# Down product of the paged experts with tokens as rows, its bias moved to the sort stage, and a new order of keys and statistics there

### What is the reference?

```python
# layer 0 feed forward: 15 routed experts (top 3) and one shared, F = 128, D = 128
scores = softmax(xt @ gate_w.T)
topk_w, topk_idx = top_k(scores, 3)
topk_w = topk_w / (sum(topk_w) + 1e-20)
comb = zeros((T, E)).at[arange(T)[:, None], topk_idx].add(topk_w)
h = einsum('td,efd->etf', xt, fc1_w) + fc1_b[:, None, :]
xh, g = h[..., :F], h[..., F:]
a = gelu(g) * xh * geglu_mult[:, None, :]
yexp = einsum('etf,edf->etd', a, fc2_w) + fc2_b[:, None, :]
y = einsum('etd,te->td', yexp, comb)
...
ys = as_ @ s_fc2_w.T + s_fc2_b
return y + ys
# layer 1 attention
k = einsum('bke,hed->bhkd', ctx, wk) + bk
v = einsum('bke,hed->bhkd', ctx, wv) + bv
```

### What was edited?

In the paged stage the down product takes the hidden values as weights, 128 tokens at a time, and the expert's down weights as moving data, so the result has tokens as rows. ScalarE's copy with bias and the four transposes back are gone, VectorE copies straight from the product's bank, and the transposed x alternates between two banks. The down bias is left out there. Instead the sort stage builds, per token, a row of its three weights by expert (`weigh`), transposes it (`turn_weights`), copies it (`copy_weights`) and multiplies it with the table of biases into the bank of the shared expert's down product. In the sort stage the loops also change their order: the values of the second key block come before the transpose back and are placed at the end of the group, the ranks come after the first stacking, statistics come before the low key part, the low key part before normalisation, and the stores of keys and values after x is stored and loaded. Two loops over k become one operation each, and the constants' semaphore of the paged stage is the sort stage's.

```diff
# second_keys: semaphores shared with attention, waits shifted by AG
-    projected, high_ready, low_ready, stacked, staged = (sem(n) for n in ("c_projected", "c_hi", "c_lo", "c_stacked", "k_staged"))
+    projected, high_ready, low_ready, stacked, staged = (sem(n) for n in ("qk_done", "qk_hi", "qk_lo", "stacked", "k_staged"))
...
# expert_sort, sync
         for g in range(FG):
-            if g:
-                keys["sync"](sp, "store_values", 2 * g - 1)
             keys["sync"](sp, "load", 2 * g + 2)
             if g:
                 keys["sync"](sp, "store_keys", 2 * g - 1)
             keys["sync"](sp, "store_values", 2 * g)
             keys["sync"](sp, "load", 2 * g + 3)
-            keys["sync"](sp, "store_keys", 2 * g)
             store(g)
             if g + RING < FG:
                 load(g + RING)
-        keys["sync"](sp, "store_values", AG - 1)
+            keys["sync"](sp, "store_values", 2 * g + 1)
+            keys["sync"](sp, "store_keys", 2 * g)
...
# expert_sort, tensor
+        def turn_weights(g):
+            pe.wait_ge(comb_ready, g + 1)
+            if g:
+                pe.wait_ge(added, g)
+            for t in range(FT):
+                last = nc.tensor.transpose(tail[0:NE, t * P:(t + 1) * P], comb[:, t, :], mem.ident[:])
+            last.then_inc(comb_turned, 1)
+
         def down(g):
+            pe.wait_ge(comb_copied, g + 1)
             if g:
                 pe.wait_ge(yT_ready, g)
+            nc.tensor.matmul(y0[:, :], bdown[:], combT, start=True, stop=False)
             for b in range(2):
                 pe.wait_ge(hidden, 2 * g + b + 1)
-                last = nc.tensor.matmul(y0[:, :], wsh[:, b, 2, :], hid[:, b], start=b == 0, stop=b == 1)
+                last = nc.tensor.matmul(y0[:, :], wsh[:, b, 2, :], hid[:, b], start=False, stop=b == 1)
             last.then_inc(down_done, 1)
...
             gate(g, 0)
             if g:
-                keys["tensor"](pe, "values", was)
                 keys["tensor"](pe, "project", was)
             up(g, 0)
+            turn_weights(g)
             gate(g, 1)
             keys["tensor"](pe, "turn", now)
...
             down(g)
             keys["tensor"](pe, "project", now)
+            keys["tensor"](pe, "turn", now + 1)
+            keys["tensor"](pe, "stack0", now)
             if more:
                 rank(g + 1)
-            keys["tensor"](pe, "turn", now + 1)
-            keys["tensor"](pe, "stack0", now)
+            keys["tensor"](pe, "values", now + 1)
             back_y(g)
             keys["tensor"](pe, "stack1", now)
-        keys["tensor"](pe, "values", AG - 1)
...
# expert_sort, scalar: copy_weights(g) comes between "high" of the block before and activate(g, 1)
+        def copy_weights(g):
+            act.wait_ge(comb_turned, g + 1)
+            if g:
+                act.wait_ge(down_done, g)
+            nc.scalar.copy(combT, tail[0:NE, :]).then_inc(comb_copied, 1)
...
# expert_sort, vector: onehot and spots each made by one operation instead of three; after place_rows:
+        def weigh(h):
+            dve.wait_ge(route, ROUTE * h + 9)
+            flat = mem.weight[:, h].rearrange("p t k -> p (t k)")
+            nc.vector.tensor_tensor(spots[:].rearrange("p t k e -> p (t k) e"), onehot[:].rearrange("p t k e -> p (t k) e"),
+                                    flat.unsqueeze(2).to_broadcast([P, FT * KTOP, NE]), ALU.mult).then_inc(place, 1)
+            dve.wait_ge(place, PLACE * h + 4)
+            if h:
+                dve.wait_ge(comb_turned, h)
+            nc.vector.tensor_tensor(comb[:], spots[:, :, 0, :], spots[:, :, 1, :], ALU.add).then_inc(place, 1)
+            dve.wait_ge(place, PLACE * h + 5)
+            nc.vector.tensor_tensor(comb[:], comb[:], spots[:, :, 2, :], ALU.add).then_inc(comb_ready, 1)
...
         for g in range(FG):
             more = g + 1 < FG
             now, was = 2 * g, 2 * g - 1
-            if g:
-                keys["vector"](dve, "place", was)
             multiply(g, 0)
+            if g + 2 < FG:
+                statistics(g + 2)
             if g:
                 keys["vector"](dve, "low", was)
-            if g + 2 < FG:
-                statistics(g + 2)
             multiply(g, 1)
...
                 route_marks(g + 1)
+            keys["vector"](dve, "low", now)
             if g + 2 < FG:
                 normalise(g + 2)
             if more:
                 place_rows(g + 1)
-            keys["vector"](dve, "low", now)
             add_residual(g)
-        keys["vector"](dve, "place", AG - 1)
+            keys["vector"](dve, "place", now + 1)
...
# expert_sort, gpsimd
-                if t == 1 and g + 2 < FG:
+                if t == 2 and g + 2 < FG:
                     scales(g + 2)
...
# expert_pages, tensor
-            if n:
-                pe.wait_ge(xT_ready, ONE + n)
+            if n >= 2:
+                pe.wait_ge(xT_ready, ONE + n - 1)
             for t in range(FT):
-                last = nc.tensor.transpose(x_ps[:, t * P:(t + 1) * P], x[:, n % RING, t, :], mem.ident[:])
+                last = nc.tensor.transpose(x_ps[n % 2][:, t * P:(t + 1) * P], x[:, n % RING, t, :], mem.ident[:])
...
             if n >= 2:
-                pe.wait_ge(yT_ready, ONE + n - 1)
-            nc.tensor.matmul(y_ps[n % 2][:, :], w[:, n % RING, 2 * P:3 * P], hid[:, n % 2], start=True, stop=True)\
-                .then_inc(down_done, 1)
-
-        def back_y(n):
-            pe.wait_ge(yT_ready, ONE + n + 1)
-            if n:
-                pe.wait_ge(y_ready, ONE + n)
+                pe.wait_ge(y_ready, ONE + n - 1)
             for t in range(FT):
-                last = nc.tensor.transpose(tail[:, t * P:(t + 1) * P], yT[:, n % 2, t * P:(t + 1) * P], mem.ident[:])
-            last.then_inc(y_back, 1)
+                last = nc.tensor.matmul(y_ps[n % 2][:, t * P:(t + 1) * P], hid[:, n % 2, t * P:(t + 1) * P],
+                                        w[:, n % RING, 2 * P:3 * P], start=True, stop=True)
+            last.then_inc(down_done, 1)
...
# expert_pages, scalar
-        def copy_y(n):
-            act.wait_ge(down_done, ONE + n + 1)
-            if n >= 2:
-                act.wait_ge(y_back, ONE + n - 1)
-            nc.scalar.activation(yT[:, n % 2], y_ps[n % 2][:, :], ACT.Identity,
-                                 bias=w[:, n % RING, WBIAS + 3:WBIAS + 4]).then_inc(yT_ready, 1)
...
# expert_pages, vector
         def copy_y(n):
-            dve.wait_ge(y_back, ONE + n + 1)
+            dve.wait_ge(down_done, ONE + n + 1)
             if n >= 2:
                 dve.wait_ge(stored[n % 2], 16 * (n // 2))
-            nc.vector.tensor_copy(y[:, n % 2].rearrange("p t d -> p (t d)"), tail[:, :]).then_inc(y_ready, 1)
+            nc.vector.tensor_copy(y[:, n % 2].rearrange("p t d -> p (t d)"), y_ps[n % 2][:, :]).then_inc(y_ready, 1)
```

More of the change, by code:

```diff
@@ L246, in attention @@
     WEIGHTS = (5, 5 + 4 + 3)[layer]
+    KEYS_MADE = layer * AG
     xt = x_dram.rearrange("(g t p) d -> p g t d", t=AT, p=P)
@@ L259, in stacks @@
     def stacks(h, n):
-        return h.times(2, AT * AG + n) if layer else h.times(4, n)
+        return h.times(2, (AT + 2) * AG + n) if layer else h.times(4, n)
     def group_of(ap, turn):
@@ L451, in stack @@
             if n == 2 * layer:
-                at_least(pe, qk_hi, h.times(1, 1))
-                at_least(pe, qk_lo, h.times(1, 1))
+                at_least(pe, qk_hi, h.times(1, 1 + KEYS_MADE))
+                at_least(pe, qk_lo, h.times(1, 1 + KEYS_MADE))
             elif n < 3:
@@ L590, in copy_xcT @@
             if layer:
-                at_least(act, qk_done, h.times(1))
+                at_least(act, qk_done, h.times(1, KEYS_MADE))
                 nc.scalar.copy(mem.xcT[:, 0:AN], tp_v[:, 0:AN]).then_inc(xcT_ready, 1)
@@ L597, in split_high @@
         def split_high(h):
-            at_least(act, qk_done, h.times(1, 1))
+            at_least(act, qk_done, h.times(1, 1 + KEYS_MADE))
             at_least(act, stacked, stacks(h, 0))
@@ L741, in split_low @@
         def split_low(h):
-            at_least(dve, qk_hi, h.times(1, 1))
+            at_least(dve, qk_hi, h.times(1, 1 + KEYS_MADE))
             hi = mem.qk[:, 0, :].bitcast(F32)
@@ L1625, in second_keys @@
     loaded, turned, copied = [sem(f"ctx_loaded{u}") for u in range(2)], sem("c_turned"), sem("c_copied")
-    w_loaded, tr_done, qk_done, v_done, v_ready = (sem(n) for n in ("w_loaded", "tr_done", "qk_done", "v_done", "v_ready"))
-    projected, high_ready, low_ready, stacked, staged = (sem(n) for n in ("c_projected", "c_hi", "c_lo", "c_stacked", "k_staged"))
+    w_loaded, tr_done, v_done, v_ready = (sem(n) for n in ("w_loaded", "tr_done", "v_done", "v_ready"))
+    projected, high_ready, low_ready, stacked, staged = (sem(n) for n in ("qk_done", "qk_hi", "qk_lo", "stacked", "k_staged"))
     pv_done, spread_before = sem("pv_done"), sem("k_spread1")
@@ L1636, in sync @@
         if what == "weights":
-            sp.wait_ge(qk_done, AG)
```

(84 more changed lines are left out.)

2 lines of the change are left out of this document (removed).

### What did one profiled run look like?

The page is one execution under the profiler, slowest core; times in us unless marked ns, Lnnn a source line. Parts: engine busy times, 40 slices in busy tenths (PEclk is TensorE's granted clock), DMA queues, the critical chain, the costliest instruction groups (busy, mean ns, idle before and its releaser), DMA issues. The chain is left out here.

```text
span 1805.0 us, 42898 instructions
## 1 busy us (share of the span) xinstructions
PE 1584.3 (88%) x13077; PEld 1229.1 (68%) x13077; DVE 1282.4 (71%) x3581; ACT 1059.8 (59%) x1937; POOL 944.5 (52%) x1075
## 2 busy tenths in 40 slices
PE   7999999977877875999972888888879999999998
PEld 6888888855545553555532777777757777777776
DVE  3999999975665662555433888888767778786875
ACT  3777777744544542555532777677655666656564
POOL 4444444436666673333327777777135656555554
PEclk9999999998888886999985999999989999999999
DMA  2433344445555654667762666676620101010100
GB/s 79 101 94 93 93 103 101 117 151 181 200 191 174 207 195 169 198 208 212 209 176 67 180 190 198 183 199 188 175 68 19 28 26 35 17 35 17 35 12 24
DMA packets 187059, 223.31 MB, mean 124 GB/s; under 512 B 22432, under 2 KB 138784, under 8 KB 186816
## 3 DMA queue, kind: packets, MB, share of 16 engines
q1 hardware_dynamic: 170688, 184.39, 34.0%
q0 software_dynamic: 16256, 37.51, 7.8%
HBM read 117.75 MB, written 87.29 MB: 114 GB/s over the span
## 5 line engine op out<-in xcount | busy, mean ns | idle before, releaser
L1597 POOL TENSOR_TENSOR ff_hl<-probs,ff_hh 128x512 fp32r<-128x512 f32 x128 | 166.5, 1301 | 198.3 <-ACT ff_hh L1301 198.3
L926 POOL DMA_INDIRECT parts<-paged,slot_now x192 | 186.0, 969 | 74.8 <-issue 53.3
L2160 POOL DMA_INDIRECT sorted<-s_xn,s_posu x192 | 185.2, 965 | 64.5 <-issue 56.8
L623 ACT ACTIVATE probs<-probs 128x1024 f32<-128x1024 f32 x128 | 137.3, 1073 | 107.0 <-DVE probs L784 99.8
L463 PE MATMUL bank<-qk,wd 128*128 128x256 f32 x768 | 144.0, 311 | 40.8 <-DVE qk L746 30.4
L489 PE MATMUL bank<-kst,qst 128*128 128x256 f32 x1024 | 164.5, 304 | 8.4 <-DVE probs L784 5.1
L1295 ACT ACTIVATE probs<-bank 128x512 f32<-128x512 f32 x176 | 105.1, 597 | 89.9 <-PE bank L1167 86.2
L489 PEld LDWEIGHTS bank<-kst,qst 128*128 128x128 f32 x1024 | 140.2, 194 | 17.6 <-issue 10.0
L463 PEld LDWEIGHTS bank<-qk,wd 128*128 128x128 f32 x768 | 106.3, 195 | 63.8 <-issue 37.5
L502 PE MATMUL bank<-ident,probs 128*128 128x128 f32 x1024 | 137.0, 277 | 13.2 <-ACT probs L623 12.1
L630 ACT COPY probsT<-bank 128x512 f32<-128x512 f32 x256 | 138.6, 598 | 10.1 <-PE bank L502 5.5
(11 more groups left out here) (277 smaller groups left out, 4473.6 us busy)
## 6 DMA issues: line engine op xcount, KB each, us to landing
kst<-kstage SPq DMA_DIRECT2D x128, 128.0 KB
vals<-vst SPq DMA_DIRECT2D x32, 512.0 KB, 3.8
keys<-kstage SPq DMA_DIRECT2D x32, 512.0 KB
kst<-keys SPq DMA_DIRECT2D x128, 128.0 KB
vst<-vals SPq DMA_DIRECT2D x32, 512.0 KB
p_x<-sorted SPq DMA_DIRECT2D x62, 256.0 KB, 2.7
paged<-p_y SPq DMA_DIRECT2D x62, 256.0 KB, 3.6
p_w<-in_wpage POOLq DMA_DIRECT2D x62, 194.0 KB, 3.6
```

The source lines that it names most:

```text
L623: nc.scalar.activation(mem.probs[:, t, :], mem.probs[:, t, :], ACT.Exp).then_inc(exp_done, 1)
L926: nc.gpsimd.indirect_dma_start(out=mem.parts[:, h.u, t, k, :], out_offset=None, in_=dram["paged"], in_offset=bass.IndirectOffsetOnAxis(ap= ...
L1597: nc.gpsimd.tensor_tensor(hl[b % LAG], hid[:, n], hh[b % LAG].bitcast(F32), ALU.subtract).then_inc(h_lo, 1)
L2160: nc.gpsimd.indirect_dma_start(out=dram["sorted"], in_=xn[:, g % RING, t, :], in_offset=None, out_offset=bass.IndirectOffsetOnAxis(ap=posu ...
```

### How fast was the old version?

| what | value |
|---|---|
| median time | 1801.21 us |
| profiled execution, its time / its span | 1806.66 us / 1805.0 us |
| TensorE matmul, weight load busy | 1584.3 us (88%), 1229.1 us (68%) |
| VectorE busy | 1282.4 us (71%) |
| ScalarE busy | 1059.8 us (59%) |
| GpSimd busy | 944.5 us (52%) |
| sort stage's scatters (L2160), first and last start | 395.3 to 692.1 us |
| paged stage's copies out (L2348), first and last start | 726.1 to 943.8 us |
| 389.6 to 692 us: TensorE busy, granted clock, DMA share | 238.92 us, 0.85, 0.53 |
| 726 to 944 us: TensorE busy, granted clock, DMA share | 209.29 us, 0.98, 0.70 |

### What happened to the run time?

The edit saved 0.56% of the run time.

The changed kernel takes 1790.76 us (median of 8 runs, 1782.93 to 1802.72) against 1801.41 us of the kernel before (8 runs, 1799.66 to 1804.92). The ratio is 0.9944, 95% interval 0.9923 to 0.9965: about 10 us faster, where 42 us were forecast. The spread of its runs is also new: 20 us against 5 us.

What follows compares the result with a forecast made beforehand. It took TensorE, never idle, to bound the paged stage and a VectorE-TensorE chain the sort stage. From 1801 us it took 24 (paged), 16 (sort) and 2 (ends): 1759 us, range 1740 to 1782.

Steps and rivals of the forecast that it cites:

- 24 us less from the paged stage: Paged stage: a page saves about 0.40 us, 62 pages 25 us, counted as 24 because transfers might hold it back.
- 16 from the sort stage: Sort stage: 3.3 us of waits gone less 2.3 us of new costs, 1.0 us gained per group, 16 us in all.
- 2 from the ends of both: Ends of the paged and sort stages: a values product and a copy chain drop out, 2 us gained.
- the back transposes' 0.44 us: Paged stage, TensorE: the transposes back take 0.44 us of each page's 3.45 us period and are dropped.
- the split down product: Paged stage, TensorE: four products of 128 tokens, eight records at 0.11 us each, 0.90 us, about as before.
- The rival: Paged weight loads unhidden, costing 14 us, and sort-stage work buying no waits, 21 us: 1836 us; chance of slower 0.04.
- The forecast's reservation: Paged stage: transfers might hold back the gain, their share going from 0.74 to about 0.84; 24 us counted, not 25.
- 3.3 us of waits gone: Sort stage, per group: waits for the low key part, x load and ranks shrink by 3.3 us together.
- 2.3 us of new work and placement losses: Sort stage, per group: TensorE's 1.3 us, VectorE's net 0.7 us and placement losses, 2.3 us together.
- the 1.3 us counted for it: Sort stage, TensorE: four small transposes and a 512-column product more, about 1.3 us per group.
- three waits: Sort stage, 14 groups: low key part 34.6 us, x load behind the key and value stores 12.5, ranks 20.7.

### Why was the prediction right in the paged stage and wrong in the sort stage?

The forecast was 1759 us: 24 us less from the paged stage, 16 from the sort stage and 2 from the ends of both.

**Paged stage: right.** The forecast took the back transposes' 0.44 us out of a period of 3.45 us, charged the split down product 0.90 us against 0.86, and counted 24 us for 62 pages. The page takes 3.04 us, the split product 0.89 us (four products, eight records with a weight load each). With the paged stage changed alone the kernel took 1772.48 us, ratio 0.9866, 24 us less. The rival, weight loads of 0.19 us that are not hidden, is refuted by the same 0.89 us. The forecast's reservation, that transfers might hold the stage back, did not come true: the DMA share went from 0.74 to 0.82 with TensorE never idle from 800 to 850 us.

**Ends of the stages: right in sign.** 2 us were counted, and from the last residual add to the first copy out it is 3.9 us less, 30.2 instead of 34.1. That is not shown to be the forecast's cause: the stretch was 29.5 us with the paged stage changed alone, and 29.8 us in the kernel before with two useless products added per sort group.

**Sort stage: wrong, and this is the miss.** The forecast counted 3.3 us of waits gone and 2.3 us of new work and placement losses per group, a gain of 16 us. The stage became 16 us longer in the trace; against the run with the paged stage alone it costs 14 us.

**The step that failed is the waits.** TensorE's time from the first to the last residual add, 15 groups, shows it (us; idle is the stretch less the busy time, clock the granted share of full speed):

| kernel | stretch | busy | idle | clock |
|---|---|---|---|---|
| before | 281.6 | 224.7 | 56.9 | 0.86 |
| changed | 297.8 | 247.5 | 50.3 | 0.88 |
| changed, low key part first | 274.3 | 246.2 | 28.2 | 0.87 |
| changed, no bias work | 257.0 | 205.3 | 51.7 | 0.93 |
| changed, two useless products per group | 272.3 | 243.1 | 29.2 | 0.99 |
| before, two useless products per group | 267.7 | 234.1 | 33.6 | 0.95 |

TensorE's busy time grew by 22.8 us, 1.5 per group, near the 1.3 us counted for it. The idle time that was to pay for it fell by 6.6 us, 0.4 per group, where 3.3 us of waits per group were counted as gone. The forecast named three waits, 67.8 us in 14 groups. TensorE's stacking product needs the low key part, which VectorE makes from the projected keys, and waited 34.6 us for it from 420 to 680 us. That wait was moved and grew. At one of the two stackings of a group it fell from 2.3 to 1.1 us, but at the other, that of the block before, where 0.25 us had been waited, it came up anew, 2.2 to 3.1 us in all groups but one. The change puts the statistics ahead of that low part in VectorE's list, and the statistics (of the normalisation) need the x load, which was only issued at the end of the group before. The total went from 34.6 to 41.7 us. VectorE's own wait for the x load, 12.5 us, stayed at 11.7, with TensorE now standing behind it. Only the third, TensorE's 20.7 us for the marks from which ranks are counted, went. The forecast had read that the load is issued earlier and that statistics come earlier, and never set the landing (3.4 us after the issue) against the new place of the statistics.

**The main cause of the shortfall is this order.** With the low key part put back ahead of the statistics, and nothing else, the changed kernel took 1761.14 us: ratio 0.9793 instead of 0.9944, 27 us. TensorE's wait for the low part fell from 41.7 to 12.9 us, and its idle time in the stage from 50.3 to 28.2 us. As a ratio the forecast was 1759 / 1801 = 0.977, so 27 of the 32 us missing are in the place of the statistics. That this kernel comes so near to the forecast is in part luck: even here TensorE's idle time is 28.7 us less than before, 1.9 us per group and not 3.3.

**The bias work: its size came out right, by luck.** 1.3 us of TensorE's time per group were counted, 21 us, and 2.3 us with VectorE's operations and all losses, some 35 us. Taking the bias work out of the changed kernel gives 36 us (ratio 0.9741 against 0.9944). But TensorE's busy time falls by 42 us then, twice what was counted for it, and its idle time not at all: with the bias work the other products of the stage run at half clock for longer. With two useless products per group in both kernels, taking the bias work out gives 18 us (0.9738 against 0.9837). In the trace the bias product takes 1.05 us at 2.4 GHz and 2.00 us at 1.2 GHz (552.81 to 553.86, and 530.12 to 532.12). The rival theory, that the bias work is the loss and the order is good, is half true: the bias is the larger price of the two, but it was in the sum; the misplaced statistics were not. The idle time of TensorE does not price an order by itself either: without the bias work it was as long as in the changed kernel, and the kernel was 22 us quicker than with the sort stage of before (ratio 0.9741 against 0.9866).

**The clock.** The forecast did not speak of it. In the changed kernel's sort stage the granted clock falls to half, 1.2 GHz, after some of the idle stretches of 2 to 3 us, and the products behind take twice as long; five groups took 22.6 to 25.2 us. It fell after the idle stretches that ended at 482.4 us (2.90 us long) and 523.9 (2.73 us), and not after those that ended at 505.4 (2.43 us) and 587.0 (2.45 us). With the low part first it fell after one of 1.86 us. So the length of the idle stretch alone does not tell, and what does is not shown. Two useless products in the idle stretch, 1.7 us of work, brought the clock from 0.87 to 0.99 between 420 and 680 us and the kernel from ratio 0.9944 to 0.9837. The Trainium skill, "TensorE: Matmul & The Clock Gate", Part 1, section "What's actually happening", says that the default state is throttled and activity releases the throttle; these runs agree, with 0.87 and 0.99. But leaving the bias work out, which is less work, raised the clock too, from 0.87 to 0.92 in the same window: where the work stands counts, and not only how much of it there is. And the clock is not what separates the two kernels: the kernel before gained the same 18 us from such products (ratio 0.9900), and putting the low part first gained 27 us at an unchanged 0.87. It explains why added work cost more than its own length.

What stays open: whether the gains add up. A kernel without the bias and with the low part first was not run, so it is not known how much of the 27 us depends on the bias work. The other thing left open is the spread of the changed kernel, 1782.93 to 1802.72 us. The clock goes with it only in part: the three quickest executions were granted 0.951 to 0.952 on average and the slowest 0.946, but one of 1795.57 us had 0.951.

### What carries over to other kernels?

When a call is moved ahead in one engine's list, write down the landing time of every input that it waits for: in an in-order list it brings its wait with it, in front of all that follows, and the engines behind that. Count a wait as gone only after following what would be the next to end it; here TensorE's total for one line grew although the wait that was aimed at had halved. And where a stage idles 2 to 3 us at a time, price added TensorE work at both clocks: here it cost 18 us where useless products kept the clock up, and 36 us as the clock was granted, each good to 6 or 7 us.

### What did the hardware show that I had not expected?

Work whose result is thrown away made both kernels faster by 18 to 19 us of about 1800, by filling idle stretches of 2.2 to 3.1 us in each sort group (granted clock 0.86 to 0.95 in the kernel before, 0.87 to 0.99 in the changed one). Without the bias work the same products gave nothing (0.9738 against 0.9741) although the clock rose from 0.92 to 0.94. And four products of 128 columns in f32, eight records with a weight load each, take 0.89 us, against 0.86 us for one product of 512 columns in two records with two weight loads: splitting it was nearly free.
